# A graph-attention and mixture-of-experts kernel: the last batch's digit comparison, the mending of lane ends, and the last sixteen output columns

## The edit

Three things are changed. In the last turn of `batch_of` the digits of the fourth step are compared at the end of the third step, and the last addition of `b2` to the experts' outputs is made after the mending. On VectorE and TensorE the handling of the lanes' ends is interleaved ahead of parts of the histogram's sums; ScalarE copies `mx` before it waits for `run`. The last stage's loop runs three turns, and its fourth turn is written out: one group of 16 columns and two groups of 8.

```diff
+        ROUNDS = NB // TB // 2 - 1
+        PARTS = ((0, 0, TB, 0), (1, 0, TB // 2, 0), (1, TB // 2, TB // 2, 1))
+        ps_off = ps_sort[:, 0:1]
...
 # GpSimd
-            with pool.Fori(0, NB // TB // 2) as i:
+            with pool.Fori(0, ROUNDS) as i:
                 for s in range(2):
+                    fetch(i, s)
+            for s in range(2):
+                fetch(ROUNDS, s)       # columns 8 to 15 of the last group signal tail_half
...
 # TensorE
-            pe.wait_ge(off_ready, 1)
-            pe.matmul(ps_sc[:, 256:257], before[:, :], rowsum[:, :], start=True, stop=True).then_inc(off_mm, 1)
             pe.wait_ge(lane_ends, 1)
             for n in range(3):
                 last = pe.transpose(ps_tr[0:SUM_W, n * P:(n + 1) * P], lane_sum[:, n, :], ident_f[:, :])
             last.then_inc(lane_endsT, 1)
-            pe.wait_ge(off_ready, 2)
-            pe.transpose(ps_front[:, 256:384], end[:, :], ident_f[:, :]).then_inc(off_mm, 1)
+            pe.wait_ge(off_ready, 1)
+            pe.matmul(ps_off, before[:, :], rowsum[:, :], start=True, stop=True).then_inc(off_mm, 1)
             pe.wait_ge(lane_carry, 1)
             pe.transpose(ps_sc[:, 0:SUM_W], lsum[:, 0:P], ident_f[0:SUM_W, 0:SUM_W])
             pe.transpose(ps_sc[:, 32:32 + SUM_W], lmax[:, 0:P], ident_f[0:SUM_W, 0:SUM_W]).then_inc(lane_carryT, 1)
+            pe.wait_ge(off_ready, 2)
+            pe.transpose(ps_front[:, 256:384], end[:, :], ident_f[:, :]).then_inc(off_mm, 1)
...
 # ScalarE, per step
-                        act.wait_ge(run_ready, n + 1)
                         act.wait_ge(orow_stored[s], j * 32 + (h * 16 + 16))
                         act.activation(orow[:, s, :, SUM_W:ROW_W] ..., mx[:, s, :, 1:CH + 1], ACT.Copy)
+                        act.wait_ge(run_ready, n + 1)
                         act.activation(orow[:, s, :, 0:SUM_W] ..., run[:, s, :, 1:CH + 1], ACT.Copy)
...
+            with act.Fori(0, ROUNDS) as i:
+                for s in range(2):
+                    finish(i, s)
+            for s, k0, K, later in PARTS:
+                finish(ROUNDS, s, k0, K, later)
...
 # VectorE, per step
-                        dve.wait_ge(hist_mm, n + 1)
-                        for q in range(4): ...      # the four comparisons into hot
                         if not (final and g == 3):
+                            digit_one_hots(j, g)
                             own_lookup(st, n + 1, (g + 1) % GROW, j * 8 + (h * 4 + 6) if s == 0 else None)
-                        if s == 1: ...              # y_out = ps_y + b2
+                        if final and g == 2:
+                            digit_one_hots(j, 3)
+                        if s == 1 and not (final and g == 3):
+                            expert_sums(j, h)
...
 # VectorE, after the last step (order of the work)
             lane_sum[1], lane_sum[0]; hist <- ps_cnt
+            memset lmax, lsum
             scan incl; rowsum
-            incl += flat_id; wait off_mm 1; rowoff; end
-            memset lmax, lsum
             laneT ... lexp ... lneg
+            incl += flat_id
             wait lane_exp; lexp, lexp, scan lsum
-            wait off_mm 2; endT
+            wait off_mm 1; rowoff; end
             wait lane_carryT; carry ... mout
+            wait off_mm 2; endT; y_out = ps_y + b2 (last one)
             tidx
...
+            with dve.Fori(0, ROUNDS) as i:
                 tail.turn(i, 2 * TAIL)
                 for s in range(2):
+                    group(i, s)
+                tail.end_turn(ROUNDS)
+            for s, k0, K, later in PARTS:
+                group(ROUNDS, s, k0, K, later)
```

More of the change, by code:

```diff
@@ L401, in build @@
         tail_rows = [sem(f"tail_rows{s}") for s in range(2)]
+        tail_half = sem("tail_half")
         dve_tail = sem("dve_tail")
@@ L701, in _, with fetch @@
             pool.wait_ge(mend_out, 16)
-            with pool.Fori(0, NB // TB // 2) as i:
-                for s in range(2):
[L706 to L710, removed]
+            def fetch(i, s):
+                lone_wait(pool, tidx_ready, i * 2 + (s + 1))
+                for c in range(TB):
+                    arrived = tail_half if isinstance(i, int) and s == 1 and c >= TB // 2 else tail_rows[s]
+                    pool.indirect_dma_start(trow[:, s, c, :], None, rows,
+                                            bass.IndirectOffsetOnAxis(ap=tidx[:, s, c:c + 1], axis=0)
+                                            ).then_inc(arrived, 16)
+            with pool.Fori(0, ROUNDS) as i:
+                for s in range(2):
+                    fetch(i, s)
+            for s in range(2):
+                fetch(ROUNDS, s)
         @block.tensor
@@ L992, in per_batch @@
                             activate(0)
+                        act.wait_ge(orow_stored[s], j * 32 + (h * 16 + 16))
+                        act.activation(orow[:, s, :, SUM_W:ROW_W].rearrange("p t f -> p f t"),
+                                       mx[:, s, :, 1:CH + 1], ACT.Copy)
                         act.wait_ge(run_ready, n + 1)
-                        act.wait_ge(orow_stored[s], j * 32 + (h * 16 + 16))
                         act.activation(orow[:, s, :, 0:SUM_W].rearrange("p t f -> p f t"),
-                                       run[:, s, :, 1:CH + 1], ACT.Copy)
-                        act.activation(orow[:, s, :, SUM_W:ROW_W].rearrange("p t f -> p f t"),
-                                       mx[:, s, :, 1:CH + 1], ACT.Copy).then_inc(orow_ready, 1)
+                                       run[:, s, :, 1:CH + 1], ACT.Copy).then_inc(orow_ready, 1)
                         if s == 0:
@@ L1013, in _ @@
             out_v = out.rearrange("(k p) d -> p k d", p=P)
-            with act.Fori(0, NB // TB // 2) as i:
-                for s in range(2):
[L1016 to L1030, removed]
@@ L1031, in _, with finish @@
-            for s in range(2):
-                act.wait_ge(out_stored[s], 16 + NB // TB // 2 * 16)
+            def finish(i, s, k0=0, K=TB, later=0):
+                n = i * 2 + (s + later)
+                here = slice(k0, k0 + K)
+                act.wait_ge(tail_var, n + 1)
+                act.activation(red[:, 3, here], red[:, 2, here], ACT.Sqrt).then_inc(tail_std, 1)
+                act.wait_ge(tail_sub, n + 1)
+                act.activation(gate[:, here, :], sc4[:, here, :], ACT.Exp, scale=1.0 / HD).then_inc(tail_exp, 1)
+                act.wait_ge(gate_ready, n + 1)
+                act.wait_ge(y_loaded[s], i * 16 + 16)
+                for e in range(EX - 2, EX):
+                    for k in range(k0, k0 + K):
+                        m = act.activation(gated[:, k, e, :], y_ring[:, s, k, e * D:(e + 1) * D], ACT.Copy,
+                                           scale=gate[:, k, e:e + 1])
+                m.then_inc(last_gated, 1)
+                act.wait_ge(out_ready, n + 3)
+                act.dma_start(out_v[:, bass.ds(i * (2 * TB) + (s * TB + k0), K), :], o_ring[:, s, here, :]
+                              ).then_inc(out_stored[s], 16)
@@ L1035, in _ @@
+            with act.Fori(0, ROUNDS) as i:
+                for s in range(2):
+                    finish(i, s)
+            for s, k0, K, later in PARTS:
+                finish(ROUNDS, s, k0, K, later)
+            act.wait_ge(out_stored[0], 16 + (ROUNDS + 1) * 16)
+            act.wait_ge(out_stored[1], 16 + (ROUNDS + 2) * 16)
         @block.vector
@@ L1300, in _, with digit_one_hots, expert_sums @@
             st = Chain(dve, dve_str)
+            def digit_one_hots(j, g):
+                dve.wait_ge(hist_mm, j * 4 + (g + 1))
+                for q in range(4):
+                    d = digit[:, bass.ds(j * 32 + (g * 8 + 2 * q), 2), :, :].rearrange("p a h b -> p (a h) b")
+                    m = V.tensor_tensor(hot[:, g % 2, 4 * q:4 * q + 4, :, :],
+                                        iota2[:, :, :].unsqueeze(1).broadcast_to([P, 4, P, 2]),
+                                        d.unsqueeze(2).broadcast_to([P, 4, P, 2]), ALU.is_equal)
+                m.then_inc(hot_ready, 1)
+            def expert_sums(j, h):
+                dve.wait_ge(y_mm, j * 2 + (h + 2))
+                dve.wait_ge(y_stored, j * 32 + (h * 16 + 16))
+                V.tensor_tensor(y_out[:, :, :], ps_y, b2_s[:, h * 2 * D:(h + 1) * 2 * D].unsqueeze(1)
+                                .broadcast_to([P, 4, 2 * D]), ALU.add).then_inc(y_ready, 1)
             def batch_of(j, final):
@@ L1381, in _ @@
             pre.step(V.tensor_copy(hist[:, :], ps_cnt))
+            mending.mark(V.memset(lmax[:, 0:1], -BIG))
+            mending.mark(V.memset(lsum[:, 0:1], 0.0))
             pre.step(V.tensor_tensor_scan(incl[:, :], ones_f[:, :], hist[:, :], 0.0, ALU.mult, ALU.add))
             V.tensor_copy(rowsum[:, :], incl[:, P - 1:P]).then_inc(off_ready, 1)
[L1384 to L1391, removed]
             dve.wait_ge(lane_endsT, 1)
@@ L1399, in _ @@
             mending.step(V.tensor_scalar(lneg[:, :], laneT[:, 2, :], -1.0, 1.0, ALU.mult, ALU.add))
```

(117 more changed lines are left out.)

## The program it belongs to

```python
# 16 batches x 1024 nodes x 64 features; 262144 edges and 16384 self loops; 4 heads, 4 experts
h = take(W.T, tokens); h = h + attention(layernorm(h)); x = layernorm(h)
g = (x @ W_gat).reshape(M, HEADS, NUM_EXPERTS)
e = leaky_relu(a_src[src] + a_dst[dst], negative_slope=0.2)
ee = exp(e - segment_max(e, dst)[dst])
alpha = ee / (segment_sum(ee, dst)[dst] + 1e-16)
agg = segment_sum(g[src] * alpha[:, :, None], dst) + b_gat
scores = layernorm(agg, ln_gamma, ln_beta).reshape(M, HEADS, NUM_EXPERTS).mean(1)
topk_s, topk_i = top_k(scores, 2); w = softmax(topk_s)
out = sum over experts of  w-of-expert * (gelu(x @ W1[e] + b1[e]) @ W2[e] + b2[e])
result = h + out
```

## Baseline

| | us |
|---|---|
| median of three runs | 2811.53 |
| profiled execution, its own time | 2813.44 |
| profiled execution, span of the trace | 2811.7 |
| VectorE busy | 2373.2 (84%) |
| TensorE busy | 2242.3 (80%) |
| GpSimd busy | 1840.0 (65%) |
| ScalarE busy | 934.7 (33%) |

### Its profile

How to read it: one execution, slowest core, us unless ns; L and a number is a source line. 1 busy time by engine, 2 the same in 40 slices (tenths; PEclk the granted TensorE clock), 3 DMA queues, 4 the chain that set the end, 5 groups by cost and what they waited for, 6 DMA issues and landing times. The chain is left out here.

```text
span 2811.7 us, 54044 instructions
## 1 busy us (share of the span) xinstructions
PE 2242.3 (80%) x19601; PEld 1932.5 (69%) x19601; DVE 2373.2 (84%) x5891; ACT 934.7 (33%) x1755; POOL 1840.0 (65%) x1861
## 2 busy tenths in 40 slices
PE   0776766149999999999999999999999999998000
PEld 0555655138888888888888888888888888887000
DVE  9999999978888888888888888788888888887476
ACT  3455555142232323223222322233222322332254
POOL 2533341067777777777777777777777777776674
PEclk9757666569999999999999999999999999999555
DMA  4111110122222222222222222222222222221343
GB/s 123 33 26 25 25 28 14 34 71 52 54 59 59 54 56 61 51 54 59 59 51 54 59 59 51 54 59 59 51 54 59 59 51 54 60 59 36 111 121 95
DMA packets 185643, 158.37 MB, mean 56 GB/s; under 512 B 87184, under 2 KB 164416, under 8 KB 184032
## 3 DMA queue, kind: packets, MB, share of 16 engines
q1 hardware_dynamic: 109600, 115.42, 13.6%
q0 software_dynamic: 58464, 35.81, 8.5%
q10 hardware_dynamic: 17392, 4.35, 0.7%
HBM read 99.57 MB, written 55.87 MB: 55 GB/s over the span
## 5 line engine op out<-in xcount | busy, mean ns | idle before, releaser
L687 POOL DMA_INDIRECT key_b<-node_table,src_i x1568 | 1540.7, 983 | 478.2 <-issue 478.2
L804 PE MATMUL ps_sort<-piece,work 128*128 128x256 bf16 x12288 | 1406.6, 273 | 21.6 <-DVE work L1255 21.6
L804 PEld LDWEIGHTS ps_sort<-piece,work 128*128 128x128 bf16 x12288 | 1190.0, 98 | 196.6 <-issue 64.2
L982 ACT ACTIVATE ex<-expo 128x136 f32<-128x136 f32 x128 | 40.5, 316 | 1234.5 <-DVE expo L1334 1234.5
L665 POOL DMA_INDIRECT shared<-vocabulary_rows,ids x128 | 155.2, 1213 | 268.8 <-DVE X L1165 195.9
L1354 DVE TENSOR_TENSOR shared<-iota,shared 128x1024 bf16<-128x1024 bf16 x512 | 319.5, 682 | 0.0
L804 PE MATMUL ps_att<-piece,work 128*128 128x256 bf16 x2304 | 268.6, 274 | 0.0
L1272 DVE TENSOR_TENSOR shared<-ps_sort,low_mask 128x512 f32<-128x512 f32 x256 | 165.0, 686 | 113.4 <-PE ps_att L804 85.2
L1255 DVE TENSOR_SCALAR work<-near_code 128x640 bf16<-128x640 bf16 (+1 forms) x1024 | 255.5, 321 | 0.0
L804 PEld LDWEIGHTS ps_att<-piece,work 128*128 128x128 bf16 x2304 | 224.9, 98 | 26.3
L1095 DVE TENSOR_TENSOR key_a<-key_b 128x1024 f32<-128x1024 f32 (+1 forms) x180 | 191.8, 1111 | 1.5
(11 more groups left out here) (258 smaller groups left out, 2564.5 us busy)
## 6 DMA issues: line engine op xcount, KB each, us to landing
spare<-row_codes SPq DMA_DIRECT2D x96, 320.0 KB
slot_rows<-orow SPq DMA_DIRECT2D x128, 204.0 KB, 1.9
key_b<-node_table,src_i POOLq DMA_INDIRECT x1568
expert_rows<-y_out SPq DMA_DIRECT2D x64, 256.0 KB
big<-expert_rows SPq DMA_DIRECT2D x8, 2048.0 KB, 7.9
spare<-row_codes SPq DMA_DIRECT2D x32, 256.0 KB
vocabulary_rows<-big SPq DMA_DIRECT2D x4, 1088.0 KB
result<-shared ACTq DMA_DIRECT2D x8, 512.0 KB, 9.5
```

The lines of the kernel that those rows point to most:

```text
L687: pool.indirect_dma_start(grow[:, i % GROW, c, :], None, table, bass.IndirectOffsetOnAxis(ap=gidx[:, i * CH + c:i * CH + c + 1], axis=0)). ...
L804: m = pe.matmul(ps_own[s][:, c, :] if c < 4 else ps_fifth[s], onehot[:, s, l, c * P:(c + 1) * P], piece[:, k, l, :, :].rearrange("p f l -> ...
```

## Expected

GpSimd was taken to set the pace until the last gather, then one chain, then a tail of gathers. Front 4.5 us and tail about 0.5, less up to 1 for new code, gave 4.3 off 2811.5: 2807.2 us, range 2803.8 to 2811.0.

## Measured

Run time stayed within half a per cent, down by 0.21%.

With the change the kernel takes 2806.10 us (median of 20 runs, 2802.62 to 2810.99), against 2811.99 us (20 runs, 2808.89 to 2815.66) without it. The ratio is 0.9979 with a 95% interval of 0.9972 to 0.9985, that is 5.9 us less (4.2 to 7.9). The trace shown here is of an execution of 2806.93 us with a span of 2805.2 us.

A forecast was written before the change was run, and what follows sets the result against it.

The forecast's parts named there:

- The loop of steps does not move: Until the last gather GpSimd sets the pace, so the loop's time should stay the same.
- The front: From the last running sum to the mended row's store: 4.5 us gained, with the comparisons moved into an earlier wait.
- the copy of the transposed lane ends 4.8 us earlier: Behind the last scan, this copy can start near 2602.2 in place of 2607.01, some 4.8 us earlier.
- would only just keep up: The gather of mrow, started at 2604.26 and landing some 2.3 us later, just meets a maximum at 2606.7.
- The tail: The last stage's row of gathers, ending in the last group: about 0.5 us gained.
- Halving the last group: Two halves of about 12.2 us, 24.5 together, put the last store at 2807.8 against 2807.44; its smaller size may save 1 us.
- The strongest way to the other side: GpSimd's 2.6 us loop-entry gap recurs on leaving; VectorE and ScalarE lose 1 to 2 us each: about 2813 us.
- The sum: Whole kernel: 4.3 us off 2811.5, so 2807.2 us.
- within 0.2%: Whole kernel's time stays within 0.2% of the time before: chance 0.70; faster (below 2805.9) 0.25, slower 0.05.
- newly entered code: In the tail, up to 1 us is lost in newly entered code.

The follow-up runs named there:

- the front alone: Changed kernel with its last stage put back to one loop of four turns of whole groups: 2808.51 us beside 2812.17, ratio 0.9987.
- the tail alone: Kernel before with only the last stage changed, three looped turns then written-out groups of 16, 8 and 8 columns: 2813.17 us beside 2815.57, ratio 0.9991.

## Afterwards

### Why the prediction was right, and which term was too small

**What the change gained.** The kernel became 5.9 us faster (ratio 0.9979, 0.9972 to 0.9985). The main cause is that the last step's digit comparisons left the chain between the last running sum and the last stage, and took TensorE's last histogram matmuls with them. With that part alone the kernel took 2811.57 us beside 2815.57, ratio 0.9987, and the stretch from the last scan's end to the last stage's first gather fell from 17.49 to 13.82 us. With the whole change it is 12.87. The comparisons put back into the changed kernel made it 16.05. The new order of the work behind the scan gives the smaller part, 0.95 us of stretch on top of the comparisons moved, and the last stage's new end gives 1.8 us more.

**The loop of steps does not move.** The prediction held that GpSimd's gathers set its pace. In seven traces VectorE waited for gathered rows ahead of the last scan, as this needs. In the eighth, of the changed kernel with the last group whole, TensorE's matmuls ahead of the comparisons took 4.46 us in place of 2.79, at a granted clock of 0.62; the comparisons then no longer fitted into VectorE's wait, and the last scan came about 0.9 us late. How often this happens is open. The whole part can't be checked to better than its scatter: the last scan ended between 2597.3 and 2603.4 us in eight traces.

**The front, forecast at 4.5 us, measured at 4.6.** The forecast was that the comparisons (2.47 us) fit into an earlier wait of 4.42 us for gathered rows. They do in four of the five traces with the comparisons there, with 1.8 to 1.9 us of the wait left. The forecast had the copy of the transposed lane ends 4.8 us earlier. Measured from the end of the last running-sum scan it came 6.64 us behind before (2607.01 less 2600.37) and 1.19 us now, 5.45 us earlier. It also said that the gathered row `mrow` would only just keep up. That row now arrives later than VectorE's chain, which waits 0.86 us for it, so that the larger gain was cut back: the maximum, the first operation that uses `mrow`, comes 6.25 us behind the scan in place of 10.92, a gain of 4.7. So the close agreement of 4.5 and 4.6 is in part luck: VectorE's chain gained more than forecast, and `mrow` took most of the surplus back. The addition of b2 (0.66 us) put back ahead of this chain changed nothing: the maximum came 6.19 us behind the scan.

The gather of that row cannot start until the last output rows are stored. Here the order of ScalarE's two copies counts: with `run` copied first the store was issued 1.22 to 1.23 us behind the scan's end and the gather 3.89 to 3.96 us (three traces); with `mx` copied first it was 1.06 and 3.74 to 3.81 us (five traces). That is some 0.15 us gained, which the prediction did not count. In the changed kernel's chain of waits it is a link of its own:

```profile
2603.74 2.42 DMA mrow<-slot_rows,mendu
2607.79 2.24 DMA slot_rows<-mout,mendu
2610.24 2.63 issue
```

The page "DMA: Bandwidth & Descriptors" of the Trainium skill (section "Anatomy of one DMA — SWDGE (gpsimd) path") puts the fixed part of such a transfer at about 2.0 us, mostly its completion; the 2.42 and 2.24 us here, for one small row per lane, lie 0.2 to 0.4 us above it.

**The tail, forecast at 0.5 us, is the term that was mis-sized: the traces show 1.8.** The prediction summed two halves at 12.2 us each, put the last store 0.4 us later than before, and took 1 us off for its smaller size. Three things differed, each by a little. (The last stage has eight groups of 16 columns; the seventh is the first that is now written out.) The written-out group of 16 columns took 19.47 us from its first operation to its store where it took 20.01 in the loop (2763.37 to 2783.38): the copy of the next indices is gone, and with it a gap of 0.16 us before it, which makes 0.21 us. The other 0.33 us lie in short gaps, such as 0.03 in place of 0.16 us between the last addition and the store; what shortened them was not separated. The two halves took 24.04 us from store to store, not 24.5 (the gate of a half took 6.65 us, not 6.8). And the end behind the last store fell from 4.26 to 3.03 us, 1.23 and not 1. Together 44.07 us from the seventh group's start to the last store became 43.51, so 0.56 us and 1.23 us are gained. The seven traces that have either form repeat it: 48.3 to 48.5 us from the seventh group's start to the end with whole groups in a loop, 46.5 to 46.6 with the written-out turn and halves. With the last stage's part of the change alone the ratio was 0.9991 (0.9982 to 1.0000). About 0.3 us of slower gathers, not the change's doing, stood against it in the changed kernel's trace.

**Halving the last group did not shorten the work ahead of the last store.** This step was right. With the last group written out whole the store came 43.21 us after the seventh group's start, with halves 43.51. (Both are sooner than the 44.07 of the kernel before, since both are written out.) VectorE's idle 4.3 us are filled, but by the second chain's own cost. These two rows, of one operation for a half and for the whole, show it:

```profile
2792.67 0.28 DVE L1484 TENSOR_TENSOR spare<-spare,gate_p 128x128 f32<-128x128 f32 x1
```

```profile
2791.47 0.42 DVE L1456 TENSOR_TENSOR spare<-spare,gate_p 128x256 f32<-128x256 f32 x1
```

Half the elements take two thirds of the time. The page "VectorE: DVE Perf Modes" of the Trainium skill (section "The TRN2 errata — SBUF-src ops pay a fixed extra latency per instruction") gives (N + 151)/0.96 ns for an fp32 addition of two tensors, which works out at an estimate of 0.29 us for 128 elements and 0.42 for 256. The two multiplications above, 0.28 and 0.42 us, agree. What the halves gained is the smaller last store, 3.03 us to the end against 4.34; less the 0.3 us by which that store is later, this is 1.0 us.

**The strongest way to the other side,** that GpSimd's gap of 2.6 us on entering its loop comes again on leaving it, did not happen. The last stage's 97th gather, the first behind the loop, followed with the same 0.30 us of idle time as its neighbours:

```profile
2735.31 1.26 POOL L712 DMA_INDIRECT spare<-slot_rows,tidx  x1 [0.30 <-issue]
2736.88 0.95 POOL L712 DMA_INDIRECT spare<-slot_rows,tidx  x1 [0.30 <-issue]
```

The seventh group began 145.79 us after the first gather where it began 145.51 us after it before, and between 145.05 and 145.57 in the four other kernels with the written-out turn. The page "Runtime: NRT & Kernel Launch" of the Trainium skill (section "Instruction fetch mechanics") says that a taken branch can stall the fetch of instructions when its target has not been fetched, and that the fetch ahead goes in sequence. The exit without a gap fits that. The 2.63 us at the loop's entry stay open: the loop's own jumps back show no gap (0.30 us, as between any two gathers), and no run separates the causes of the gap at the entry.

**The sum.** 4.3 us were forecast as the likeliest, 2807.2 us, and 2806.1 us measured (5.9 us less), inside the range of 2803.8 to 2811.0. The likeliest case of the three was named as within 0.2%, with 0.70; the ratio 0.9979 lies just past that bound, and its interval reaches over it. The front's 4.5 us and the tail's 0.5 add to 5.0; the sum took 0.7 us off for newly entered code. No run shows such a loss: with the last stage's part alone the stretch from the first gather to the last store was 188.59 us against 189.58. So two terms made the difference, the tail's missing 1.3 us and this 0.7. The traces add up to 4.6 and 1.8 less 0.3 us of slower gathers, 6.1 us.

**What stays open.** The times of the parts, 3.7 us for the front alone and 2.5 us for the tail alone, add to about the whole, but their intervals are each some 5 us wide. The split by stretches rests on one trace of each kernel, though fronts and tails that are alike repeat from trace to trace. The order of the two copies on ScalarE, and the new order of the work behind the scan, were not tried alone.

### What to carry to other kernels

Follow the chain through the other engine: an operation moved out of it takes with it whatever waited for its result, here 3.7 us for comparisons of 2.5. Before you shorten one chain, find the one that arrives next beside it, since it caps the gain. And splitting a last piece to fill an idle gap pays little when its chain is made of small operations: price it by rows of both sizes, and count the shorter final store by itself. A wait that is to hide moved work should be looked at in several traces: here 4.42 us were enough in four traces and not in a fifth.

### What the runs showed of the hardware that was not expected

The last histogram matmuls, sixteen of 128x128, took 1.08 us in the step before and 1.89 us behind the last scan, where they came 12.57 us after TensorE's last work. The granted clock was 0.97 in the stretch from 2560 to 2595 us of the kernel before, close to the full 2.4 GHz, and 0.50, which is the lower level of 1.2 GHz, in the stretch from 2595 to 2618 us:

```profile
2560.00:2595.00 35.00, 29.78 (x283) 26.18 (x280) 26.51 (x74) 6.93 (x12) 25.96 (x28) 0.97 0.15 34
2595.00:2618.00 23.00, 3.99 (x24) 2.78 (x24) 13.13 (x47) 3.39 (x6) 2.10 (x3) 0.50 0.15 45
```

The columns are the stretch, its length, the busy times of TensorE's matmuls and weight loads, VectorE, ScalarE and GpSimd, the granted clock, the share of the DMA engines and GB/s. So the comparisons' place cost more than their own time also because the matmuls behind them ran at the lower clock, 0.8 us longer. Being made earlier did not by itself give the clock back: ahead of the last scan they came only 3.1 us after TensorE's last work, and still took 1.89 us in two traces (granted clock 0.50), 1.70 in the changed kernel's (0.58 in the stretch from 2593 to 2595 us), 1.68 and 1.20 in two others. There they are off the chain.

The other surprise is the scatter: the time to the last scan's end differed by 6 us among eight traces, as much as the whole gain, while the stretches behind it repeated to 0.1 us (12.85, 12.86 and 12.87 us in the three kernels with the same front).
